# Four stage borders of a graph and MoE network: ELU inside the attention, norms with two VectorE passes, early weight loads, a reordered attention of picked tokens

**Trace summary.** One profiled execution on the slowest core, in us unless ns is written; L12 is line 12 of the kernel. 1 busy time (PEld: TensorE's weight loads), 2 busy tenths in 40 slices (PEclk: granted clock), 3 DMA queues, 4 the chain that ended last, 5 costly groups with the idle time before them and its releaser, 6 DMA issues. The chain is left out here.

```text
span 3277.7 us, 35650 instructions
## 1 busy us (share of the span) xinstructions
PE 2723.7 (83%) x12628; PEld 2016.3 (62%) x12629; DVE 2086.1 (64%) x3134; ACT 1294.3 (39%) x1728; POOL 302.0 (9%) x148
## 2 busy tenths in 40 slices
PE   6877957888547957997999987998999599988869
PEld 3556942333227944555999986997888455565544
DVE  6765998999744545973988887406768660124351
ACT  1572218889310001014888872216556210013210
POOL 0000000000046850000000004300000000000001
PEclk9987558999758978998999997998999699999879
DMA  1557416110035545424532314425345310000031
GB/s 64 149 161 192 153 64 250 47 47 32 29 88 201 199 148 186 171 81 142 151 97 85 98 48 156 155 72 173 122 123 149 116 37 29 29 30 1 1 86 47
DMA packets 173004, 344.95 MB, mean 105 GB/s; under 512 B 28820, under 2 KB 94812, under 8 KB 172090
## 3 DMA queue, kind: packets, MB, share of 16 engines
q1 hardware_dynamic: 127924, 253.57, 25.4%
q10 hardware_dynamic: 35968, 73.97, 6.3%
q0 software_dynamic: 8960, 15.41, 1.8%
HBM read 259.93 MB, written 82.91 MB: 105 GB/s over the span
## 5 line engine op out<-in xcount | busy, mean ns | idle before, releaser
L1284 PE MATMUL rg1a_acc<-rg1a_values,rg1a_high 125*125 125x193 f32 x2400 | 407.1, 334 | 41.4 <-DMA rg1a_values<-values_dram 21.2
L1284 PEld LDWEIGHTS rg1a_acc<-rg1a_values,rg1a_high 125*125 125x125 f32 x2400 | 402.6, 192 | 46.2 <-DMA rg1a_values<-values_dram 23.5
L1446 PE MATMUL gat_acc<-far_u,gat_ft 125*65 125x512 f32 x720 | 286.7, 539 | 73.4 <-DVE far_u L1509 72.8
L1326 DVE TENSOR_TENSOR rg1a_high<-rg1a_high,rg1a_lowb 125x625 f32<-125x625 f32 x240 | 194.4, 810 | 117.5 <-ACT rg1a_lowb L1302 102.5
L1446 PEld LDWEIGHTS gat_acc<-far_u,gat_ft 125*65 125x65 f32 x720 | 93.8, 142 | 262.5 <-issue 171.4
L1080 PE MATMUL rg_out<-rg_w,rg_hT 128*125 128x384 f32 x720 | 232.6, 486 | 0.0
L1968 PE MATMUL rg2a_acc<-rg2a_value_part,rg2a_wts_part 125*125 125x512 f32 x600 | 206.0, 343 | 28.8 <-DVE rg2a_wts_part L1685 19.2
L1301 ACT ACTIVATE rg1a_high<-rg1a_rows,rg_ks 125x625 f32<-125x625 f32 x240 | 196.3, 818 | 70.9 <-PE rg1a_acc L1284 41.4
L1969 PE MATMUL rg2a_acc<-rg2a_value_part,rg2a_wts_part 125*125 125x512 f32 x600 | 206.7, 344 | 0.0
L1970 PE MATMUL rg2a_acc<-rg2a_value_part,rg2a_wts_part 125*125 125x512 f32 x600 | 205.1, 342 | 0.0
L1080 PEld LDWEIGHTS rg_out<-rg_w,rg_hT 128*125 128x125 f32 x720 | 135.0, 188 | 96.6
(11 more groups left out here) (433 smaller groups left out, 5189.1 us busy)
## 6 DMA issues: line engine op xcount, KB each, us to landing
rg2a_values<-values_dram SPq DMA_DIRECT2D x90, 384.0 KB, 3.3
rg1a_values<-values_dram SPq DMA_DIRECT2D x240, 96.0 KB, 1.9
rg_mask<-far_dram SPq DMA_DIRECT2D x60, 312.5 KB, 3.4
moe_raw<-in_L_ffn_w SPq DMA_DIRECT2D x16, 1152.0 KB, 7.1
gat_rows<-rows_dram SPq DMA_DIRECT2D x12, 1250.0 KB, 5.8
rg1a_rows<-shift_dram SPq DMA_DIRECT2D x24, 625.0 KB, 6.8
relw_chunk<-in_L_gnn_W ACTq DMA_DIRECT2D x36, 384.0 KB, 3.3
sorted_dram<-gat_zeros SPq DMA_DIRECT2D x30, 384.0 KB, 11.1
```

What stands on the lines that cost most here:

```text
L1284: last = pe.matmul(tile_of(u, d), wts[i % HB][:, d * TP:(d + 1) * TP], stream[i % 4][:, :], start=first and d % per_bank == 0, stop=final, ...
L1326: dve.tensor_tensor(high[i % HB][:, 0:w], high[i % HB][:, 0:w], lowb[i % LB][:, 0:w], op=ALU.max).then_inc(max_done, 1)
L1446: last = pe.matmul(acc[h % 2][0:WIDTH, b, 0:c1 - c0], ft[:, t, h, :], wts[i % HB][:, c0:c1], start=(t == 0), stop=(t == NT - 1))
```

**Starting point.**

| what | value |
|---|---|
| time, median of 3 (range) | 3283.45 us (3280.91 to 3285.84) |
| profiled execution, its span | 3279.46 us, 3277.7 us |
| busy PE, DVE, ACT, POOL | 2723.7, 2086.1, 1294.3, 302.0 us |
| routing block: first and last VectorE instruction begin | 913.54, 931.65 us |
| slots cast (`moe_slots`), first scatter | 945.05, 945.57 us |
| double norm: first row pass begins, last pass begins | 2570.43, 2595.94 us |
| one tile of it: three VectorE passes | 0.68, 1.02, 0.96 us |
| last norm, mean of its three passes | 675, 958, 958 ns, x10 |
| ELU stage, VectorE, mean of a pass over 768 columns | 564 (clip), 554 (minus 1), 958 (join) ns, x10 |
| ELU stage, low halves on VectorE | 541 ns, x20 |
| attention of picks, TensorE busy: scores, turns, context | 54.7, 32.9, 54.1 us |

**Computes.**

```
x = x + L0_gnn(_layernorm(x))     # 12 heads, edge softmax, relu
x = x + L0_ffn(_layernorm(x))     # 8 experts, top 2: gelu(flat @ w1[e] + b1[e]) @ w2[e] + b2[e]
x = x + L1_gnn(_layernorm(x))     # two relational attention layers, 4 heads and 1 head
x = x + L1_ffn(_layernorm(x))     # routed token mixer, below

# L1_gnn
h = rgat_conv(x, W1, q1, k1, b1, src, dst, edge_type, HEADS1, OUT1, n)
h = jax.nn.elu(h)
out = rgat_conv(h, W2, q2, k2, b2, src, dst, edge_type, HEADS2, OUT2, n)

# L1_ffn
normed = _ln(hidden_states, g1, b1)
scores = sigmoid(normed @ Wr + br)
idx = top_k(-scores, k)                       # k = round(0.15 * 1250)
q, kk, v = normed @ Wq + bq, normed @ Wk + bk, normed @ Wv + bv
probs = softmax(q . kk / sqrt(64))            # 12 heads, used for the picked tokens only
attn_out = (probs @ v) @ Wo + bo
mix_out = (normed + scores * pooled) @ Wm + bm
h = hidden_states + where(picked, attn_out, mix_out)
return h + gelu(_ln(h, g2, b2) @ W1 + bf1) @ W2 + bf2
```

**Change tried.** It touches seven places. (1) The high and low halves of the first expert's weights are made in the norm's block, the low ones by VectorE, where GpSimd made them in the routing block; the gate is turned in the slots' block, not in routing. (2) The slot numbers are worked out ahead of the tables and gates. (3) ELU is done per unit of `attend`: one exponential on ScalarE at step 8 of the next unit and two VectorE passes at step 12; `elu_and_turn` becomes `turn_in_parts`, with three pairs of banks. (4) Affine norms use two VectorE passes a tile where they used three; the double norm has `z` from ScalarE. (5) The key weights are loaded at the start of the double norm, ahead of the store of `x`. (6) The weights of the feed-forward and its `x` are loaded in the norm ahead of it. (7) In the attention of picks, the context has a bank of its own and the turns share one; unit i-1's context runs between the two turn halves of unit i.

```diff
@@ normalize, affine case
-                    link(dve.tensor_scalar(dst[:, t, :], src[:, t, :], mean_var[:, t, 0:1], std_inv[:, t:t + 1],
-                                           op0=ALU.subtract, op1=ALU.mult))
-                    link(dve.tensor_tensor(dst[:, t, :], dst[:, t, :], affine[0:TP, 0, :], op=ALU.mult))
-                    dve.tensor_tensor(dst[:, t, :], dst[:, t, :], affine[0:TP, 1, :], op=ALU.add).then_inc(rows_done, 1)
+                    link(dve.scalar_tensor_tensor(out=dst[:, t, :], in0=src[:, t, :], scalar=mean_var[:, t, 0:1],
+                                                  in1=affine[0:TP, 0, :], op0=ALU.subtract, op1=ALU.mult))
+                    dve.scalar_tensor_tensor(out=dst[:, t, :], in0=dst[:, t, :], scalar=std_inv[:, t:t + 1],
+                                             in1=affine[0:TP, 1, :], op0=ALU.mult, op1=ALU.add).then_inc(rows_done, 1)
...
@@ normalize_twice: the same two passes on VectorE; sync and scalar
+            keys.load(sp)
             for a, b in SPLIT:
                 sp.dma_start(keep_in[a:b, :, :], x[a:b, :, :]).then_inc(kept, 16)
...
             for t in range(NT):
+                act.activation(z[:, t, :], x[:, t, :], ACT.Identity, bias=offset[:, t:t + 1],
+                               scale=std_inv[:, 0, t:t + 1]).then_inc(z_done, 1)
                 act.wait_ge(turned, t + 1)
...
@@ attend
+    EXP_AT, ELU_AT = 8, 12
...
+            def exponential(u):
+                act.wait_ge(acc_out, u + 1)
+                if u:
+                    act.wait_ge(elu_done, u)
+                act.activation(below[:, 0:min(span, NT - units[u][1]), :], outputs(u), ACT.Exp).then_inc(below_exp, 1)
...
+                if u and i % per_unit == EXP_AT:
+                    exponential(u - 1)
...
+        def elu(dve, u):
+            low = below[:, 0:min(span, NT - units[u][1]), :]
+            dve.wait_ge(below_exp, u + 1)
+            dve.tensor_scalar(low, low, 1.0, -1.0, op0=ALU.min, op1=ALU.add).then_inc(below_done, 1)
+            dve.wait_ge(below_done, u + 1)
+            dve.scalar_tensor_tensor(out=outputs(u), in0=outputs(u), scalar=0.0, in1=low, op0=ALU.max,
+                                     op1=ALU.add).then_inc(elu_done, 1)
...
+                if i % per_unit == ELU_AT and u >= 1:
+                    elu(dve, u - 1)
...
@@ RouterLogits, called in the norm's block: make_high in the tile loop, make_low behind the rows
+    def make_high(self, act, t):
+        for n in range(2):
+            if t == 4 * n + 4:
+                if n == 0:
+                    act.wait_ge(self.first_in, 32)
+                act.activation(self.expert_weights.parts_of(n, 0)[0], self.expert_weights.raw[n][:, :],
+                               ACT.Copy).then_inc(self.high, 1)
+
+    def make_low(self, dve):
+        for n in range(2):
+            dve.wait_ge(self.high, n + 1)
+            high, low = self.expert_weights.parts_of(n, 0)
+            dve.tensor_tensor(low, self.expert_weights.raw[n][:, :], high.bitcast(F32),
+                              op=ALU.subtract).then_inc(self.low, 1)
+        dve.wait_ge(self.low, 2)
...
@@ route
-            for n in range(2):
-                pool.wait_ge(high_done, n + 1)
-                high, low = expert_weights.parts_of(n, 0)
-                pool.tensor_tensor(low, expert_weights.raw[n][:, :], high.bitcast(F32),
-                                   op=ALU.subtract).then_inc(split, 1)
...
@@ turn_in_parts (elu_and_turn before)
+        @block.tensor
+        def _(pe):
+            for t in range(NT):
+                if t >= 3:
+
+                    pe.wait_ge(low_out, 2 * (t - 2))
+                turn_tile(pe, g, banks[t % 3], h, t, turned)
...
@@ attend_picked
+            def turn(i, half):
+                if half == 0:
+                    pe.wait_ge(scaled, i + 1)
+                if 2 * i + half:
+
+                    pe.wait_ge(turned_out, 2 * i + half)
+                for k in range(5):
+                    t = half * 5 + k
+                    last = pe.transpose(turn_ps[:, k * QT:(k + 1) * QT], probs[i % 2][:, t * TP:(t + 1) * TP],
+                                        g.ident[0:QT, 0:QT])
+                last.then_inc(turned, 1)
...
                 pe.wait_ge(turned_out, 2 * i + 2)
-                at = slice(h % 2 * DH, h % 2 * DH + DH)
+                if i:
+                    pe.wait_ge(ctx_out, i)
                 for t in range(NT):
-                    last = pe.matmul(score_ps[i % 2][at, 0, 0:QT], v[:, t, h * DH:(h + 1) * DH],
+                    last = pe.matmul(ctx_ps[at, 0:QT], v[:, t, h * DH:(h + 1) * DH],
                                      probsT[i % 2][:, t, :], start=(t == 0), stop=(t == NT - 1))
...
             for i in range(len(units)):
                 if i + 1 < len(units):
                     scores(i + 1)
-                context(i)
+                turn(i, 0)
+                if i:
+                    context(i - 1)
+                turn(i, 1)
+            context(len(units) - 1)
...
@@ attend_picked, VectorE
             for i in range(len(units)):
+                if i >= 3:
+                    take_context(i - 3)
                 first_half(i)
-                if i >= 1:
-                    take_context(i - 1)
                 second_half(i)
...
@@ attend_picked, ScalarE: exponential(i + 1) between the two copies of unit i
+                    act.activation(probsT[i % 2][:, half * 5:half * 5 + 5, :].rearrange("p t q -> p (t q)"),
+                                   turn_ps[:, 0:5 * QT], ACT.Copy).then_inc(turned_out, 1)
+                    if half == 0 and i + 1 < len(units):
+                        exponential(i + 1)
```

More of the change, by code:

```diff
@@ L443, in turn_tile, with normalize @@
     last.then_inc(tiled, 1)
-def normalize(g, tag, src, dst, dstT, gamma=None, beta=None, eps=1e-5, beside=None, stats=None, stored=None):
+def normalize(g, tag, src, dst, dstT, gamma=None, beta=None, eps=1e-5, beside=None, stats=None, ahead=None, stored=None):
     with ExitStack() as ctx:
@@ L501, in _ @@
                                       op0=ALU.subtract, op1=ALU.mult).then_inc(rows_done, 1)
+                if other:
+                    other.make_low(dve)
             else:
@@ L521, in _ @@
                                        ACT.Copy).then_inc(copied, 1)
+                    if other:
+                        other.make_high(act, t)
                 if other:
@@ L1303, in _ @@
                                bias=ks_low[:, t, c:c + 1]).then_inc(exp_done, 1)
+            exponential(len(units) - 1)
+        def elu(dve, u):
[5 more added lines that the diff above has]
+                                     op1=ALU.add).then_inc(elu_done, 1)
         def take_out(dve, link, u):
@@ L1830, in __init__ @@
         self.w_in, self.w_turned, self.w_copied = s.sem("logit_w_in"), s.sem("logit_w_turned"), s.sem("logit_w_copied")
+        self.high, self.low = s.sem("logit_high"), s.sem("logit_low")
         self.rows_made, self.rows_out, self.made = s.sem("logit_rows_made"), s.sem("logit_rows_out"), s.sem("logit_made")
@@ L1876, in finish, with route @@
         pe.wait_ge(self.made, 1)
-def route(g, logit_ps, X, gate, gateT, rank, expert_weights, first_in):
+def route(g, logit_ps, X, gate, rank, expert_weights):
     with ExitStack() as ctx:
@@ L1890, in route @@
         top = s.sb("route_top", [TP, NT])
-        gate_ps = s.ps("route_gate", [X, 3, 512])
         v_chain, before_done, shifted, exp_done = s.sem("route_vc"), s.sem("route_before_done"), s.sem("route_shifted"), s.sem("route_exp")
-        gated, gate_turned, gate_out = s.sem("route_gated"), s.sem("route_gate_turned"), s.sem("route_gate_out")
-        zeroed, high_done, split = (s.sem(f"route_{x}") for x in ("zeroed", "high_done", "split"))
+        gated, zeroed = s.sem("route_gated"), s.sem("route_zeroed")
         block = s.block()
@@ L1945, in _ @@
                               op=ALU.mult).then_inc(gated, 1)
[L1946 to L1950, removed]
+            dve.wait_ge(gated, 1)
         @block.scalar
         def _(act):
[L1954 to L1957, removed]
             act.wait_ge(shifted, 1)
@@ L2039, in _ @@
             pe.matmul(ps[1][:, 0:NT * X], ones[:, :], flat, start=True, stop=True).then_inc(counted, 1)
+            for t in range(NT):
+                last = pe.transpose(bias_ps[t // 8][0:X, t // 4 % 2, (t % 4) * TP:(t % 4 + 1) * TP], gate[:, t, :],
+                                    g.ident[0:TP, 0:TP])
+            last.then_inc(gate_turned, 1)
             pe.wait_ge(b2_in, 16)
+            pe.wait_ge(gate_out, 2)
             for t in range(NT):
@@ L2067, in _, with of_choice @@
                 link(dve.tensor_tensor(begin[:, e + 1:e + 2], begin[:, e:e + 1], tiles[:, e:e + 1], op=ALU.add))
+            link(dve.tensor_scalar(first_slot[:, :], begin[:, 0:X], float(P), None, op0=ALU.mult))
+            link(dve.tensor_tensor(place[:, :, :], place[:, :, :],
```

(76 more changed lines are left out.)

138 lines of the change are left out of this document (56 added, 82 removed).

**After the run.** New time over old: 0.9722, so faster.

The changed kernel takes 3190.0 us (median of 4 runs, 3189.59 to 3192.21), the kernel before, timed beside it, 3282.18 us (4 runs, 3276.29 to 3285.84). The ratio is 0.9722, with a 95% interval of 0.9705 to 0.9739: 92 us less. Executions of one kernel differ: 25 of the kernel before lie between 3275.51 and 3294.83 us, and ten of the kernel with ELU moved alone between 3254.33 and 3287.16. Ratios are of fast executions; one slow execution, the profiled one of the attention alone (3306.93 us), is left out of its ratio.

The account below looks back on a forecast made before the run. The chain of waits was taken to reach back only through the feed-forward, so stages were summed: -24, -11, -10, -7, -12, -17 and +11, together about -70, giving 3213 us, range 3195 to 3236.

Parts of the forecast that it names:

- the attention of the picks: Attention of picked tokens: own context bank and context between turn halves let TensorE run nearly without gaps, -24 us.
- The step that failed there: Attention of picked tokens: TensorE has 5.9 us of work a unit, VectorE about 2.9, ScalarE about 2.4.
- ELU inside the graph attention: First graph attention: 16 us of VectorE work moves in, 8 counted back, 3 for the last unit: +11 us.
- ELU's own block: ELU stage: of some 32 us of VectorE passes 11 stay, TensorE's turns set about 15: -17 us.
- Routing: Routing: two slow VectorE instructions -8, gate's turn and earlier slots some -5, ScalarE's halves in the norm 2: -11 us.
- Early loads: Key weights loaded early, -10 us if the store behind keeps up; feed-forward's 7.8 us wait for loads, -7.
- The fear that the store of `x`: Store of x holds the norm's end; with graph-attention stalls it eats all savings, 3295 us; slower by over 0.2%: 0.02.
- Norms: Two norms: about 0.6 us a tile lost, 20 tiles, so -12 us.

**Why the prediction was wrong, and where it was right.**

**The sum.** The kernel went from 3282.18 to 3190.0 us, -92 (ratio 0.9722, 0.9705 to 0.9739). The forecast was -70, 3213 us with a range of 3195 to 3236. The way and all the places were right; three sizes were not, and the range was too narrow for them: the attention of the picks by 8 us, the move of ELU by 9, the norms, the loads and routing by 5 together.

**The main cause is the attention of the picked tokens, -31.9 us between the two traces, the largest single part.** (The two norms and the early loads, in four places, make -32.0 together.) With the old attention put back into the changed kernel it took 3237.8 us, 48 more. Two things make it up. A unit of one head fell from 6.51 to 5.46 us, because TensorE no longer waits 0.65 us for the copies of the turned probabilities and 0.42 us for the context to be taken; 24 units make 25 us. The rest is TensorE's clock. In the trace before, the granted clock fell from 2.4 to 1.2 GHz five times for a short while in the loop, and a unit with such a fall in it took some 8.0 us in place of 6.5, about 7 us in all. With the two gaps filled with spare matmuls, at the same unit length (6.49 us), no fall was left after the loop's start, and the loop took 161.9 us in place of 169.9, its clock 0.98 in place of 0.92. With the old attention put back into the changed kernel four falls stood in the loop again. The Trainium skill ("TensorE: Matmul & The Clock Gate", Part 1) has the throttled state as the default and activity as what lifts it. The run with spare matmuls agrees, since more work there took less time; the trace of the new attention alone does not, for TensorE was busy for 135.9 of 136.5 us there and its clock stayed at 1.2 GHz throughout. Two smaller terms nearly cancel: the projection behind the loop took 3.6 us less, for in the kernel before it ran in part at the low clock, and the changed kernel's clock was low for longer at the start of the stage (13.7 us for 6.8). Neither is shown to come from the change.

**The step that failed there:** the prediction let only the gaps go (-24, and they gave 25) and put the clock at nothing, for it took TensorE's busy time over the stage as its work, 5.9 us a unit (54.7 + 54.1 + 32.9 us over 24). That busy time is a mean over two clocks: the contexts of one unit show 1.84 us at 2.4 GHz and 3.30 at 1.2 (before), and their sum fell from 54.1 to 45.7 us with no matmul less, as it also did in the old order with the gaps filled. At the high clock a unit is 5.46.

**The second step that failed, ELU inside the graph attention: +11 forecast for steps and tail, +5.5 measured.** TensorE stood 20.2 us before matmuls for something that the profile put down to VectorE, and the prediction took from this that half of the 16 us of added VectorE work would show. With ELU moved alone these 20.2 us stayed as they were and the 240 steps took 431.5 us (431.8 before); with the two passes done twice they took 445.8, and the wait grew to 33.1. So VectorE had slack, for about one ELU and no more. A wait that names an engine says nothing of the slack that this engine has in the rest of the stage. In the full change the steps took 434.2 us, and in the run with the old attention put back, where this code is the same, 438.9; the five traces without ELU there have 429.6 to 435.1, so the price lies between 0 and 7 us and is not known closer. ELU's own block was mis-sized too: with the tail of the last unit in it 17.1 us went, where 14 were forecast.

**Routing was right, -11 forecast and -12.8 measured up to the relational layer.** VectorE instructions of 5.55 and 3.83 us stood beside GpSimd's two passes of 5.5 us and fell to 0.82 and 0.24 when the passes left; with that move alone the kernel took 3278.2 us, -6.3 (ratio 0.9983, 0.9969 to 0.9996), routing 8.7 shorter and the norm 3.5 longer. In the trace before, the two slow instructions both end just behind a GpSimd pass, and the reductions between them, with one input, take their usual 0.82 and 0.24 us beside the second pass. The Trainium skill ("SBUF — State Buffer", section "Who interferes with whom") says the same: a VectorE instruction with two SBUF inputs contends with a GpSimd instruction that reads SBUF, and a reduction does not; the trace agrees in both.

**Early loads were right, -17 forecast and -17.8 measured.** The first key matmul came 0.5 us behind the norm where it had come 11.9 behind, the first feed-forward matmul 0.4 where it was 6.9. The fear that the store of `x`, now behind 2304 KB of weights, would hold the norm's end did not come true: the double norm shrank by 7.0 us.

**Norms were right in kind, -12 forecast and -14.2 measured.** Three passes of 0.68, 1.02 and 0.96 us became two of 1.01 and 1.02. The saving of 0.62 a tile makes 12.4, and the wait for the affine rows was 2.2 and 2.7 us in place of 2.9 and 4.0.

**What stays open.** The attention alone gave -31 us (ratio 0.9878 to 0.9933) and its removal from the full change +48. Norms with loads (-24), ELU (-8.7) and halves (-6.3) alone add up with it to 70 of the 92 us. Part of what is missing is the early slots and the gate's turn out of routing, about 7 us by the traces (routing 12.6 us shorter where the halves alone gave 8.7, the slots cast 3 us sooner), which had no run of their own. The remaining 15 us were not traced to a cause. The clock in the attention of the picks is large enough to hold them: the six traces with the old attention have 215.8 to 227.2 us for that stage with the same code, and the profiled kernel before has the shortest of them. Why the clock stays low for a longer or shorter time at the stage's start was not tested, nor why the four runs of the full change agree within 3 us.

**What to carry to other kernels.**

Before pricing a stage by TensorE's busy time, look at the granted clock of its windows: busy time at two clocks is not work, and closing small gaps in a loop gives back more than the gaps (here 25 us of gaps and some 7 of clock in the loop). To learn whether gaps cost clock, fill them with spare matmuls and leave the order alone. Where an added burst is to hide in another engine's loop, double it in an experiment: the first copy here cost 0 to 7 us and the second 14, so what a first burst cost does not price a second.

**What the runs showed of the hardware that was not expected.**

- The clock did not rise with busy work at once. In the profiled run of the attention alone TensorE's clock stood at 1.2 GHz for 136.5 us, of which it was busy for 135.9, before it rose to 2.4 GHz. The stage starts with waits: in the trace before, TensorE was busy 4.6 of its first 8 us. At the same place, with the old order, it stayed low for 6.8 us in the trace before and for 34.1 with ELU moved alone. No run here shows what sets this.
- From the first copy of the projected outputs to the next norm, the same code everywhere, the traces have 32.4 us at a clock of 0.98 or more, or 39.7 to 40.2 at about 0.66. Five of six traces with the old attention have the long form, and neither of the two with the new one. But the run with the gaps filled has it too, at 40.1 us, so it does not take the gaps in the loop to make it, and what does is not shown.
- Two small gaps of 0.65 and 0.42 us in a unit of 6.5 were enough to let TensorE's clock fall four or five times in a loop of 167 to 177 us, in each of the six traces with the old attention; with the gaps filled it did not fall once after the loop's start.
